# A two-layer depthwise block on TensorE: fp32 products replaced by fp16 products of high and low parts

**Profile.** The page is one execution under the profiler, slowest core; times in us unless marked ns, Lnnn a source line. Parts: engine busy times, 40 slices in busy tenths (PEclk is TensorE's granted clock), DMA queues, the critical chain, the costliest instruction groups (busy, mean ns, idle before and its releaser), DMA issues.

```text
span 3843.8 us, 176626 instructions
## 1 busy us (share of the span) xinstructions
PE 3568.8 (93%) x64768; PEld 2913.2 (76%) x64768; DVE 2737.2 (71%) x6624; ACT 2106.6 (55%) x3972; POOL 893.4 (23%) x969
## 2 busy tenths in 40 slices
PE   5999999999999999999999999999999999999999
PEld 3677777778777777777778777787777787777786
DVE  5677777777767777677777677777777777767862
ACT  2565555556555556555565554565565565555562
POOL 1122222222222222222222222222222222222221
PEclk9999999999999999999999999999999999999999
DMA  5566666666666666666666666666666666666653
GB/s 128 102 159 145 149 150 148 153 150 153 148 151 151 157 151 148 150 156 151 156 154 151 150 153 150 145 155 152 147 155 154 147 151 152 152 148 159 150 124 79
DMA packets 1407163, 565.17 MB, mean 147 GB/s; under 512 B 1307202, under 2 KB 1381411, under 8 KB 1406371
## 3 DMA queue, kind: packets, MB, share of 16 engines
q1 hardware_dynamic: 1369506, 453.07, 53.6%
q0 software_dynamic: 36864, 100.71, 9.1%
HBM read 305.13 MB, written 248.41 MB: 144 GB/s over the span
## 4 chain that ended last, share of the span: by engine, by line
PE 53%; SPq 27%; DMA 9%; issue 9%; DVE 2%; DVEq 0%; POOL 0%; POOLq 0%
PE ps_l L793 51%; SPq L296 13%; SPq L307 8%; DMA out_dram<-X 8%; SPq L317 1%; SPq L360 1%; PE ps_l L814 1%; DVE X L715 1%; DMA BT<-bias_scratch 1%; DVE BN L646 1%; SPq L320 1%; PE ps_sum L786 1%; SPq L331 1%; SPq L327 1%; SPq L271 0%
## 5 line engine op out<-in xcount | busy, mean ns | idle before, releaser
L793 PE MATMUL ps_l<-N,HK 64*64 64x252 f32 (+3 forms) x43008 | 3425.6, 374 | 0.1
L793 PEld LDWEIGHTS ps_l<-N,HK 64*64 64x64 f32 x43008 | 2334.7, 134 | 327.0 <-issue 4.8
L793 PE MATMUL ps_l<-U,MY 64*64 64x252 f32 (+1 forms) x18432 | 2226.1, 390 | 209.5 <-issue 199.8
L483 ACT ACTIVATE N<-X,COEF 128x256 f32 (+2 forms) x3840 | 2077.5, 591 | 97.7 <-PE ps_l L793 26.8
L793 PEld LDWEIGHTS ps_l<-U,MY 64*64 64x64 f32 x18432 | 1328.6, 139 | 451.5 <-issue 268.0
L444 POOL DMA_DIRECT2D out_dram<-X x768 | 524.5, 689 | 2551.1 <-DVE X L725 2511.4
L646 DVE BATCH_NORM_STATS2 BN<-X 128x6 f32 (+1 forms) x3072 | 1038.8, 411 | 32.7 <-DMA X<-in_x_dram 13.7
L715 DVE SCALAR_TENSOR_TENSOR X<-ps_l,X 64x512 f32 (+3 forms) x1152 | 793.7, 689 | 355.5 <-PE ps_l L793 323.7
L725 DVE SCALAR_TENSOR_TENSOR X<-ps_l,C,X 128x512 f32 (+1 forms) x768 | 571.3, 744 | 567.9 <-PE ps_l L793 552.9
L490 ACT ACTIVATE COEF<-MOM 128x8 f32<-128x8 f32 x128 | 26.7, 208 | 1585.9 <-DVE MOM L683 1585.9
L814 PE MATMUL ps_l<-ONES,BT 64*64 64x256 f16 x3072 | 434.0, 274 | 23.4 <-DMA BT<-bias_scratch 20.6
(11 more groups left out here) (67 smaller groups left out, 157.8 us busy)
## 6 DMA issues: line engine op xcount, KB each, us to landing
X<-in_x_dram SPq DMA_DIRECT2D x1536, 128.0 KB, 3.4
out_dram<-X SPq DMA_DIRECT2D x768, 128.0 KB, 4.0
out_dram<-X POOLq DMA_DIRECT2D x768, 128.0 KB, 3.9
HK<-hankel_scratch SPq DMA_DIRECT2D x192, 469.0 KB, 6.9
hankel_scratch<-STAGE SPq DMA_DIRECT2D x32, 1407.0 KB
HM<-shift_scratch SPq DMA_DIRECT2D x192, 48.0 KB, 3.3
BT<-bias_scratch SPq DMA_DIRECT2D x192, 1.0 KB
C<-l_coef_scratch SPq DMA_DIRECT2D x96, 2.0 KB, 3.6
```

Of the source, the lines that this page charges most:

```text
L483: act.activation(dst, src[:, :, i, :], IDENT, scale=COEF[kind][rows, h, i:i + 1], bias=COEF[kind][rows, h, NI + i:NI + i + 1]).then_inc(do ...
L793: ins = pe.matmul(ps[OWN[o], images, x0:x1], w, v[:, images, x0 + dx:x1 + dx], start=first, stop=last)
```

**Old kernel.**

| what | value |
|---|---|
| time, median of 3 | 3832.13 us (3824.53 to 3846.92) |
| profiled execution | 3845.6 us, its span 3843.8 us |
| TensorE matmul (PE) busy | 3568.8 us (93%), 64768 instructions |
| TensorE weight load (PEld) busy | 2913.2 us (76%) |
| VectorE (DVE) busy | 2737.2 us (71%) |
| ScalarE (ACT) busy | 2106.6 us (55%) |
| GpSimd (POOL) busy | 893.4 us (23%) |
| chain that ended last | PE 53%, DMA queue of SyncE (SPq) 27%, DMA 9% |
| DMA | 565.17 MB, mean 147 GB/s |

**Reference program.**

```python
# layer 0: displace each group of 8 channels by a rounded offset, then a 3x3 depthwise Gaussian
x = x + _L0_conv_ref(_gn(x), L0_conv_offset)
# layer 1: sum of depthwise 7x7, 5x3, 3x5, (1x7 then 7x1), (1x5 then 5x1), plus bias
x = x + _L1_conv_ref(_gn(x), L1_conv_w77, L1_conv_b77, ...)

def _gn(v, G=32, eps=1e-5):            # 12 channels of 384 in a group
    g = v.reshape(B_, G, C_ // G, H_, W_)
    m = jnp.mean(g, axis=(2, 3, 4), keepdims=True)
    s = jnp.var(g, axis=(2, 3, 4), keepdims=True)
    return ((g - m) / jnp.sqrt(s + eps)).reshape(v.shape)
```

**Change tried.** Every product is now made of fp16 operands. A value is split into a high part (rounded to fp16) and a low part (the difference, again in fp16), and so are the matrices of both layers; the tables in memory hold two fp16 parts instead of one fp32 value, and have the same bytes.

First layer: three products for each of three taps (high by high, high by low matrix, low by high matrix), nine fp16 matmuls in 64x64 quarters. ScalarE rounds the displaced frame to H0 in an operation over 128x2048, and GpSimd subtracts to get L0 (before, it copied the frame).

Second layer: HL holds for each image half the high part on one partition half and the low part on the other. The products of a tap with the high matrix contract all 128 partitions (high and low parts together) into 64 output partitions, over 512 elements (`both_parts`); the products with the low matrix take the high parts alone in 64x64 quarters (`low_rows`). ScalarE makes five more operations for each block, four over 64x1024 and one over 128x1024, and GpSimd makes four subtractions over 64x1024. N1 has one buffer instead of three, HL has three, H0 and L0 two each.

The order of the operations of a step changes on VectorE, ScalarE and TensorE. The diff, cut to its core (the set-up of the tables, the load of the bias and the removed order of TensorE and VectorE are left out):

```diff
-        U0 = sb("U0", [P, 3, BLK], f32)
-        N1 = sb("N1", [P, 3, BLK], f32)
-        HK = sb("HK", [P, GC, ROW], f32)
-        STAGE = sb("STAGE", [P, ROW + H], f32)
-        MY = sb("MY", [P, NQ, TAPS0, H], f32)
-        HM = sb("HM", [P, NQ, TAPS0, H], f32)
+        H0 = sb("H0", [P, 2, BLK], f16)
+        L0 = sb("L0", [P, 2, BLK], f16)
+        N1 = sb("N1", [P, BLK], f32)
+        H1 = sb("H1", [P, BLK // 2], f16)
+        HL = sb("HL", [P, 3, 2, BLK], f16)
+        HK = sb("HK", [P, GC, ROW], f16)
...
-            def displace(g, k):
+            def low_l0(g, k):
 
                 q = k % NQ
                 at = displacement(pool, nth, g, k)
-                pool.wait_ge(n0_ready, nth((g * PERIOD + k + 1) * NI))
-                if live(g, k - 3):
-                    pool.wait_ge(l0_done, nth(2 * (g * PERIOD + k - 2)))
-                pool.tensor_copy(U0[:, k % 3, :].rearrange("p (n x) -> p n x", x=W), frame(at)).then_inc(u0_ready, 1)
+                pool.wait_ge(h0_ready, nth(g * PERIOD + k + 1))
+                if live(g, k - 2):
+                    pool.wait_ge(l0_done, nth(2 * (g * PERIOD + k - 1)))
+                if live(g, k - LAG):
+                    pool.wait_ge(l1_ready, nth((g * PERIOD + k - LAG + 1) * L1_OPS))
+                pool.tensor_tensor(L0[:, k % 2, :].rearrange("p (n x) -> p n x", x=W), frame(at),
+                                   H0[:, k % 2, :].rearrange("p (n x) -> p n x", x=W), ALU.subtract).then_inc(l0_ready, 1)
+
+            def low_l1(g, k):
+
+                n = g * PERIOD + k
+                pool.wait_ge(l0_ready, nth(n + LAG if live(g, k + LAG - 1) else NBLOCKS))
+                for r in range(2):
+                    if r > 0:
+                        pool.wait_ge(l1_ready, nth(n * L1_OPS + r))
+                    pool.wait_ge(h1_ready, nth(n * H1_OPS + r + 1))
+                    pool.tensor_tensor(part(HL[OWN[1 - r], k % 3, r, :], 0), part(N1[OWN[r], :], 0),
+                                       part(HL[OWN[r], k % 3, r, :], 0), ALU.subtract).then_inc(l1_ready, 1)
+                pool.wait_ge(h1_ready, nth(n * H1_OPS + 3))
+                for r in range(2):
+                    pool.wait_ge(l1_ready, nth(n * L1_OPS + r + 2))
+                    pool.tensor_tensor(part(HL[OWN[r], k % 3, r, :], 1), part(N1[OWN[r], :], 1),
+                                       H1[OWN[r], :].rearrange("p (c m) -> p c m", c=BC), ALU.subtract)\
+                        .then_inc(l1_ready, 1)
 
             def steps(g, ks):
                 nonlocal slot
                 slot = slots(pool, g)
                 for k in ks:
+                    if live(g, k - LAG + 1):
+                        low_l1(g, k - LAG + 1)
                     if live(g, k - LAG - 1):
                         store(g, k - LAG - 1)
                     if live(g, k + 1):
-                        displace(g, k + 1)
-
-            displace(0, 0)
+                        low_l0(g, k + 1)
+
+            low_l0(0, 0)
...
             def normalise_l0(g, k):
 
                 act.wait_ge(coef_ready[0], nth(g * NH + k // NQ + 1))
                 if live(g, k - 1):
-                    act.wait_ge(u0_ready, nth(g * PERIOD + k))
+                    act.wait_ge(l0_ready, nth(g * PERIOD + k))
                 for i in range(NI):
                     scaled(g, k, 0, i, n0_images[:, :, i, 0:W], ALL, n0_ready)
+                at = displacement(act, nth, g, k)
+                act.wait_ge(n0_ready, nth((g * PERIOD + k + 1) * NI))
+                if live(g, k - 2):
+                    act.wait_ge(l0_done, nth(2 * (g * PERIOD + k - 1)))
+                act.activation(H0[:, k % 2, :].rearrange("p (n x) -> p n x", x=W), frame(at), IDENT).then_inc(h0_ready, 1)
 
             def normalise_l1(g, k):
 
                 act.wait_ge(coef_ready[1], nth(g * NH + k // NQ + 1))
                 if isinstance(g, int) and g * PERIOD + k == 0:
                     act.wait_ge(l1_scratch_stored, 16 * 4)
+                if live(g, k - 1):
+                    act.wait_ge(h1_ready, nth((g * PERIOD + k) * H1_OPS))
+                    act.wait_ge(l1_ready, nth((g * PERIOD + k) * L1_OPS))
+                for i in range(NI):
+                    scaled(g, k, 1, i, n1_images[:, :, i, :], ALL, n1_ready)
+                act.wait_ge(n1_ready, nth((g * PERIOD + k + 1) * NI))
                 if live(g, k - 3):
                     act.wait_ge(conv_done, nth((g * PERIOD + k - 2) * BC))
-                for i in range(NI // 2):
-                    scaled(g, k, 1, i, n1_images[:, k % 3, :, i, :], ALL, n1_ready)
-                for i in range(NI // 2, NI):
-                    for r in range(2):
-                        scaled(g, k, 1, i, n1_images[OWN[1 - r], k % 3, :, i, :], OWN[r], n1_ready)
+                for r in range(2):
+                    act.activation(part(HL[OWN[r], k % 3, r, :], 0), part(N1[OWN[r], :], 0), IDENT).then_inc(h1_ready, 1)
+                act.activation(H1[:, :].rearrange("p (c m) -> p c m", c=BC), part(N1[:, :], 1), IDENT).then_inc(h1_ready, 1)
+                for r in range(2):
+                    act.activation(part(HL[OWN[1 - r], k % 3, r, :], 1), part(N1[OWN[r], :], 1), IDENT)\
+                        .then_inc(h1_ready, 1)
 
             def steps(g, ks):
                 nonlocal s3
@@ -520,12 +561,12 @@
                 for k in ks:
                     if live(g, k - LAG + 1):
                         normalise_l1(g, k - LAG + 1)
+                    if live(g, k + 3) and (k + 3) % NQ == NQ - 1:
+                        root(g, k + 3, 0)
+                    if live(g, k + 1):
+                        normalise_l0(g, k + 1)
                     if live(g, k - 1) and (k - 1) % NQ == NQ - 1:
                         root(g, k - 1, 1)
-                    if live(g, k + 1):
-                        normalise_l0(g, k + 1)
-                    if live(g, k + 4) and (k + 4) % NQ == NQ - 1:
-                        root(g, k + 4, 0)
 
...
+                    starts0 = live(g, k + 4) and (k + 4) % NQ == NQ - 1
+                    ends0 = live(g, k + 3) and (k + 3) % NQ == NQ - 1
+                    if live(g, k - 1):
+                        evacuate(g, k - 1, 1)
+                    if ends0:
+                        variances(g, k + 3, 0)
                     if live(g, old):
+                        residual(g, old, 3)
+                    if live(g, k - 1):
+                        statistics(g, k - 1, 1)
+                    if ends1:
+                        row_sums(g, k - 1, 1)
+                    if live(g, new):
+                        residual(g, new, 0)
                     if live(g, k + 4):
                         statistics(g, k + 4, 0)
+                    if starts0:
+                        row_sums(g, k + 4, 0)
+                    if live(g, k):
+                        evacuate(g, k, 0)
                     if ends0:
+                        shifts(g, k + 3, 0)
+                    if live(g, k + 1) and (k + 1) % PERIOD < NQ:
+                        l0_matrix(g + (k + 1) // PERIOD, (k + 1) % PERIOD)
                     if ends1:
                         variances(g, k - 1, 1)
+                    if live(g, new):
+                        residual(g, new, 1)
                     if ends1:
                         shifts(g, k - 1, 1)
                     if live(g, new):
+                        residual(g, new, 2)
...
+            def tap_l0(k, c, r, t):
+
+                q, product = k % NQ, t // K0
+                j = (R0, *(n for n in range(K0) if n != R0))[t % K0]
+                x0, x1 = max(0, R0 - j), min(W, W + R0 - j)
+                w = MY[OWN[r], q, 2 * j + (1 if product == 1 else 0), :]
+                v = (H0, H0, L0)[product][OWN[r], k % 2, c * NP:(c + 1) * NP].rearrange("p (i x) -> p i x", i=NI)
+                ps = ps_l0[:, c * NP:(c + 1) * NP].rearrange("p (i x) -> p i x", i=NI)
                 for o in (r, 1 - r):
                     images = slice(0, NI // 2) if o == r else slice(NI // 2, NI)
+                    ins = pe.matmul(ps[OWN[o], images, x0:x1], w, v[:, images, x0 + j - R0:x1 + j - R0],
+                                    start=t == 0, stop=t == JOBS0 - 1)
                 return ins
 
+            def rows_l1(k, c, rows, tap):
+
+                return HK[rows, (k % NQ) * BC + c, :].rearrange("p (a m) -> p a m", a=TAPS)[:, tap, 0:H]
+
+            def images_l1(k, c, rows, o):
+
+                return HL[rows, k % 3, o, c * NP:(c + 1) * NP].rearrange("p (i x) -> p i x", i=NI)
+
+            def both_parts(k, c, t):
+
                 ps = ps_l1[(k + c) % 3][:, :].rearrange("p (i x) -> p i x", i=NI)
+                for o in range(2):
+                    if t == 0:
+                        pe.matmul(ps[OWN[o], :, :], BT[:, k % NQ, c, :], ONES[:, :].rearrange("p (i x) -> p i x", x=W),
+                                  start=True, stop=False)
+                    else:
+                        n = t - 1
```

(152 more changed lines are left out.)

47 lines of the change are left out of this document (14 added, 33 removed).

**Effect.** The change made the kernel slower: 4545.23 us (median of 4, 4541.89 to 4551.12) against 3833.51 us beside it, a ratio of 1.186 (95% interval 1.182 to 1.189). That is 23.6 us a block in place of 20.0.

A forecast was written before the change was run, and what follows sets the result against it. TensorE was taken to bound the old kernel; after, its 15.6 us a block, with ScalarE and GpSimd near 15, plus 1.3 us of waits gave 16.9 us, 3245 us, and about 95 us for start and end: 3340 us, range 3120 to 3720.

The forecast's parts named there:

- The forecast's loads: Work per block expected after the change: TensorE about 15.6 us, ScalarE about 15.5, GpSimd 8.4 or 14.1.
- TensorE's 15.6 us a block: TensorE's matmuls: 512 passes a block in place of 656, 78%, so a fall from 20.0 to about 15.6 us.
- ScalarE was given 15.5 us: ScalarE per block: 16 kept operations, 8.7 us, plus six new ones at 1.2 to 12.4 us, middle 6.8.
- GpSimd was given 8.4 to 14.1 us: GpSimd per block: length of three 1.9 us copies and four 0.69 us stores, 8.4 us; 14.1 if two inputs cost double.
- I add 1.3 us of waits: Per block: three engines near 15 us hand single buffers (N1, then HL) to one another; 1.3 us added, giving 16.9 us.
- The gain to 3340 us: Whole kernel: 16.9 us a block, 3245 us, plus about 95 us for start and end; chance of faster 0.86.
- The forecast's one way to end slower: ScalarE: if an element costs 1.5 ns, 21.1 us a block, about 4150 us; chance of slower 0.11.

**Why the prediction was wrong.**

**Main cause.** The kernel became 712 us slower because a loop of waits through the group norm became longer than a step of work, and no engine's load did it: TensorE, the busiest, was busy 74% of the time. The loop: TensorE's first layer, VectorE's evacuation, statistics, variances and coefficients, ScalarE's normalisation and rounding, GpSimd's subtractions, and TensorE again. It closes in part through order alone: each engine runs both layers in one queue, in order, so a wait of one layer holds up the other. The kernel was run with coefficients that nothing waits for: each unit (three blocks that share coefficients) took those of the unit before, and the square roots came a step later. With all of the new arithmetic kept it took 3923 us: 622 of the 4545 us are this loop. That is still 89 us over the old kernel beside it (3834 us). With each subtraction of GpSimd cut to 64 columns as well it took 3685 us, 238 us less again, so the subtractions cost more than this rest.

**The forecast's loads nearly held.** It took the longest load of an engine, TensorE's 15.6 us a block, added 1.3 us of waits, and 95 us for start and end: 3340 us. Undisturbed, a channel takes TensorE 3.69 us in the trace after, 14.8 us for the four of a block; over the whole run, at a lower clock, it was busy 3358.0 / 192 = 17.5 us a block. ScalarE was given 15.5 us and has 2950.6 / 192 = 15.4. GpSimd was given 8.4 to 14.1 us and has 2935.4 / 192 = 15.3, since a subtraction over 2048 elements took 4.07 us and one over 1024 took 2.13, where twice a copy would be 3.8 and 1.9. VectorE was left out: it went from 14.3 to 16.1 us. The busiest of these is still some 6 us short of the 23.6 us a block that were measured (start and end included).

**The step that failed is "I add 1.3 us of waits".** It treated the engines as stations that run side by side, took the longest and added a little. The kernel took some 6 us a block beyond its busiest engine. ScalarE alone stood 721.9 us for the variances and 628.6 us for the coefficients, 7.0 us a block together. The forecast had no such wait: it thought only of single buffers handed over, and of the two that it named, N1 is single but HL has three. A loop is not bounded by one engine's load: its latencies add up, and the change lengthened several of them (six new operations on ScalarE of together 7.2 us a block, 12.6 us of subtractions on GpSimd in place of one copy of 1.9 us).

**The new order was not priced.** The first layer's statistics need only the loaded X. In the old kernel VectorE worked out their coefficients a step before they were used; now it does so in the step in which they are needed, behind an evacuation that waits for TensorE, and ScalarE waited up to 9.0 us for them in a unit. With that one line moved ahead of the statistics the kernel took 4128 us, 417 us less. Order and subtractions are not separate sums: with the subtractions cut to 64 columns alone it took 3848 us (697 less), with both edits 3793 us (753 less, not 1114). Both shorten the same loop.

**VectorE against GpSimd at SBUF was not priced.** A product of masks that takes 0.38 us took 3.79 us, from 2009.84 to 2013.63 us, while a GpSimd subtraction ran from 2009.46 to 2013.52. The Trainium skill (GPSIMD Engine Reference, Specifications) says that GpSimd's SBUF interfaces are shared with VectorE, with contention with VectorE's instructions in a 2-port mode or with two SBUF inputs. For two inputs the trace agrees: the square of the mean with both operands in SBUF reached 3.2 us, and with one from PSUM stayed at 0.17 us. The product of masks and the clamp of the variance have one full tensor as input; which mode they ran in no row shows. With one operand of the square and of the clamp in PSUM the kernel took 4443 us, 102 us less. That was not all of it: with the subtractions cut VectorE was busy 437 us less with the same instructions. These lengthened operations lie in the loop, so the 697 us that the cut saved are GpSimd's own time and VectorE's together; no run separates them.

**The gain to 3340 us was not there even without the loop.** With the loop broken and the subtractions cut the kernel took 3685 us, in one run, and its chain was SyncE's transfers (SPq 50%, DMA 17%). The page before already showed SPq 27% and DMA 9%, and the forecast passed over it. That the transfers are the floor is read from the chain; no run changed them.

**The clock** follows the waits, as far as the runs show: after a wait of 8.4 us the same 14 matmuls took 3.17 us instead of 1.65, and the granted clock, 0.97 before and 0.85 after the change, was back at 0.91 with the same matmuls when the loop was broken. Slow matmuls are part of the loop in their turn; what they add to the total was not tried by itself.

**The forecast's one way to end slower was not it.** It said that the kernel would take about 4150 us if an element cost ScalarE 1.5 ns; from 1910 ns at 2048 and 1055 ns at 1024 elements it is 0.83 ns. The kernel ended slower for another reason.

**What to carry to other kernels.**

When the engine that bounds a kernel is relieved, don't stop at the next busiest engine: follow the longest ring of dependencies and of queue order (statistics, coefficients, normalisation, matmul, evacuation), add its latencies along the queues, and compare it with the steps that it may span. Waits that cost nothing under a full engine (ScalarE's 1585.9 us for the variances before) can become the bound when that engine gets faster, so coefficients belong in the queue as early as their inputs allow. Look, too, at the second entry of the chain before: a big gain may run into it.

**What the runs showed of the hardware.**

- VectorE operations with all operands in SBUF can be held while GpSimd works at SBUF: a product over 128x8 elements took up to 3.2 us beside two-input subtractions and up to 1.9 us beside the old kernel's copies, the median being 0.17 us, and with one operand in PSUM at most 0.18 us. Not every kind is held: the reciprocals over 128x8 took at most 0.21 us, the statistics over 256 elements at most 0.43.
- The sum of it is large: with the same 6639 instructions VectorE was busy 3089.3 us beside full subtractions and 2652.3 us beside subtractions over 64 columns.
- A GpSimd subtraction into fp16 took 4.07 us over 2048 elements a partition on 128 partitions, and 2.13 us over 1024 on 64 partitions; half of the partitions saved nothing for each element.
- fp16 matmuls on quarters and halves of the array ran side by side: a channel has 64 in quarters of about 250 columns and 16 in halves of about 500, which is an estimated (64 x 250 / 4 + 16 x 500 / 2) / 2400 = 3.33 us at one column a cycle and 2.4 GHz, and takes 3.69 us. The Trainium skill (TensorEngine Tiling (Array Packing), Key Properties) says that a change of the tiling mode drains the engine. At the two changes in a channel the trace has 0.40 and 0.20 us in which no weights are loaded, which fits; no run left the changes out.
